# Attention scores in four row tiles of the array instead of eight half-width tiles

**Trace summary.** One profiled execution on the slowest core, in us unless ns is written; L12 is line 12 of the kernel. 1 busy time (PEld: TensorE's weight loads), 2 busy tenths in 40 slices (PEclk: granted clock), 3 DMA queues, 4 the chain that ended last, 5 costly groups with the idle time before them and its releaser, 6 DMA issues.

```text
span 442.7 us, 12750 instructions
## 1 busy us (share of the span) xinstructions
PE 398.4 (90%) x4968; PEld 301.7 (68%) x4968; DVE 274.5 (62%) x679; ACT 280.3 (63%) x813; POOL 222.0 (50%) x245
## 2 busy tenths in 40 slices
PE   4999997899999999999949999999999998999860
PEld 3896755577777677768737677767777775875640
DVE  0135466457766776687535776778569767565446
ACT  0333788676678677767727677867787768566222
POOL 0400366224557654774346654774388437723553
PEclk9999999999999999999979999999999999899995
DMA  8973103300041304230330303230323002410112
GB/s 259 401 270 124 48 5 122 138 4 3 1 161 59 114 1 133 81 120 2 105 110 12 110 0 135 78 120 1 121 93 121 2 30 73 166 50 1 49 47 95
DMA packets 19231, 39.48 MB, mean 89 GB/s; under 512 B 1865, under 2 KB 5449, under 8 KB 18151
## 3 DMA queue, kind: packets, MB, share of 16 engines
q1 hardware_dynamic: 18599, 37.72, 24.9%
q10 hardware_dynamic: 576, 0.96, 0.8%
HBM read 26.49 MB, written 8.39 MB: 79 GB/s over the span
## 4 chain that ended last, share of the span: by engine, by line
PE 76%; DVE 9%; ACT 6%; issue 4%; DMA 4%; SPq 1%; POOL 0%; DVEq 0%; ACTq 0%
PE ps_q L879 20%; PE ps_out L944 17%; PE ps_t L904 12%; PE ps_s L893 7%; PE ps_pv L919 6%; PE ps_out L840 4%; ACT prob L490 3%; PE ps_s L816 3%; PE ps_s L959 2%; DMA raw<-in_w0k 2%; DVE sm L677 1%; ACT pt L499 1%; DVE mx L670 1%; PE ps_pv L816 1%; DVE y L699 1%
## 5 line engine op out<-in xcount | busy, mean ns | idle before, releaser
L354 POOL TENSOR_TENSOR prob<-prob,rc 128x308 f32<-128x308 f32 x128 | 92.1, 724 | 170.7 <-DVE rc L679 169.4
L490 ACT ACTIVATE prob<-ps_s,mx 128x77 f32<-128x77 f32 x512 | 120.8, 327 | 0.7 <-DVE mx L670 0.7
L499 ACT ACTIVATE pt<-ps_t 77x512 f32<-77x512 f32 x128 | 76.2, 595 | 68.1 <-PE ps_t L904 67.6
L670 DVE TENSOR_REDUCE mx<-ps_s 128x4 f32<-128x308 f32 x128 | 54.7, 470 | 53.7 <-PE ps_s L893 53.7
L904 PE MATMUL ps_t<-ident,prob 128*77 128x128 f32 x512 | 80.8, 281 | 3.9 <-ACT pt L499 3.3
L677 DVE TENSOR_REDUCE sm<-prob 128x4 f32<-128x308 f32 x128 | 59.8, 467 | 38.7 <-ACT prob L490 38.5
L904 PEld LDWEIGHTS ps_t<-ident,prob 128*77 128x77 f32 x512 | 62.7, 149 | 24.0 <-issue 9.0
L879 PE MATMUL ps_q<-x_h,wq_h 128*128 128x512 f32 x128 | 55.0, 429 | 0.0
L879 PE MATMUL ps_q<-x_h,wq_l 128*128 128x512 f32 x128 | 54.2, 424 | 0.0
L333 POOL TENSOR_TENSOR x_l<-x_raw,x_h 128x512 fp32r<-128x512 f32 x32 | 41.1, 1287 | 21.5 <-ACT x_h L443 21.5
L893 PEld LDWEIGHTS ps_s<-k1T,q 32*64 32x64 f32 x2048 | 26.5, 132 | 36.2 <-issue 30.0
(11 more groups left out here) (111 smaller groups left out, 605.6 us busy)
## 6 DMA issues: line engine op xcount, KB each, us to landing
x_raw<-in_xT SPq DMA_DIRECT2D x8, 1024.0 KB, 6.8
y<-in_x SPq DMA_DIRECT2D x28, 256.0 KB, 2.7
out<-y SPq DMA_DIRECT2D x28, 256.0 KB, 2.0
p_b<-p_a SPq DMA_DIRECT2D x8, 154.0 KB
mask_sb<-in_mask SPq DMA_DIRECT2D x7, 154.0 KB, 6.4
raw<-in_w0k SPq DMA_DIRECT2D x2, 512.0 KB, 6.7
raw<-in_w0q SPq DMA_DIRECT2D x2, 512.0 KB, 10.4
raw<-in_w0v SPq DMA_DIRECT2D x1, 1024.0 KB, 12.9
```

What stands on the lines that cost most here:

```text
L354: nc.gpsimd.tensor_tensor(ap, ap, wide(rc[:, k % 2, h], KEYS), ALU.mult).then_inc(prob_done, 1)
L490: e = nc.scalar.activation(prob[:, k % 2, h, t], ps_s[:, h, t * KEYS:(t + 1) * KEYS], ACT.Exp, bias=mx[:, k % 2, h, t:t + 1])
L499: nc.scalar.activation(pt[:, h], ps_t[0:KEYS, :], ACT.Copy).then_inc(pt_ready, 1)
L670: nc.vector.reduce_max(mx[:, k % 2, h], ps_s[:, h, 0:TILES * KEYS].rearrange("p (t k) -> p t k", k=KEYS), AX_X, negate=True).then_inc(max_ ...
```

**Timings so far.**

| | before |
|---|---|
| median of 3 runs | 444.42 us (442.5 to 444.43) |
| the profiled execution | 444.52 us, span 442.7 us |
| TensorE matmuls busy (PE) | 398.4 us, 90% of the span, 4968 records |
| TensorE weight loads busy (PEld) | 301.7 us, 68% |
| VectorE / ScalarE / GpSimd busy | 274.5 / 280.3 / 222.0 us |
| granted TensorE clock, mean | 0.976 of full speed |
| share of TensorE in the chain that ended last | 76% |

**Task.**

```python
# first attention
scores = einsum('bsd,btd->bst', q, k); scores = where(mask == 0, NEG, scores)
x = einsum('bst,btd->bsd', softmax(scores), v) + x
# second attention: Q, K, V in 16 heads of 32 channels
scores = einsum('bhqd,bhkd->bhqk', Q, K) / sqrt(32)      # the change acts here
context = einsum('bhqk,bhkd->bhqd', softmax(scores), V)
out = layernorm(context @ W_o.T + b_o + x) * gamma + beta
```

**Change tried.** The loop over the two halves of a 128-row tile goes. One score matmul now takes all 128 query rows of a tile as weights, 32 channels by 128 columns, and writes all 128 partitions of its bank. A unit has 4 tiles x 4 heads = 16 score matmuls instead of 32; sources, targets, waits and everything else stay.

```diff
                 for t in range(TILES):
-                    for r in range(0, P, P // 2):
-                        for h in range(GROUP_HEADS):
-                            rows_of = slice(h * HEAD_DIM, (h + 1) * HEAD_DIM)
-                            mm = nc.tensor.matmul(ps_s[r:r + P // 2, h, t * KEYS:(t + 1) * KEYS],
-                                                  q[rows_of, k % 2, t * P + r:t * P + r + P // 2],
-                                                  k1T[rows_of, g, b % 2 * KEYS:(b % 2 + 1) * KEYS], start=True, stop=True)
+                    for h in range(GROUP_HEADS):
+                        rows_of = slice(h * HEAD_DIM, (h + 1) * HEAD_DIM)
+                        mm = nc.tensor.matmul(ps_s[:, h, t * KEYS:(t + 1) * KEYS], q[rows_of, k % 2, t * P:(t + 1) * P],
+                                              k1T[rows_of, g, b % 2 * KEYS:(b % 2 + 1) * KEYS], start=True, stop=True)
                 mm.then_inc(s_done, 1)
```

**After the run.** The kernel now needs 0.68% more time.

The changed kernel is slower, by less than forecast: 447.16 us (median of 20 runs, 443.35 to 454.28) against 443.00 us (20 runs, 440.92 to 444.97). The ratio is 1.0068 with a 95% interval of 1.0042 to 1.0095, some 3 us. The ratio leaves out four runs of the changed kernel above 450 us, so it is smaller than that of the medians. The profiled execution took 444.57 us, its span is 442.8 us.

A forecast was written before the change was run, and what follows sets the result against it. TensorE was taken to bound the kernel, with score stages becoming bound by weight loads: 0.23 us a unit, 7.4 us in 32 units, 6.6 us after waits, so 444.4 + 6.6 = 451.0 us, range 439.0 to 459.0.

The forecast's parts named there:

- The load becomes the limit: Score stage: a 128-column load, some 116 ns, no longer hides under a pass of at most 73 ns; eight take 0.93 us.
- The size of that term: Score stage: 0.93 us of loads against 0.70 us of issue now, 0.23 us a unit, 7.4 us in 32 units.
- The loss reaches the end: TensorE, 76% of the chain: almost all a score stage loses reaches the end, 6.6 of 7.4 us.
- The step that failed: Sum for the whole kernel: 7.4 us of loads, a little under waits, so 444.4 + 6.6 = 451.0 us.
- its rival: Score stage: held by instruction count, falls to eight 73 ns passes, 0.58 us; 440.6 us; chance of over 0.5% faster 0.22.
- loads and passes of a tile would not overlap at all: Score stage: a pass costs 189 ns, the stage 1.51 us, the time about 470 us; called unlikely, no chance of its own.

**Why the prediction was right in its direction and wrong in its size.**

The main cause of the outcome: each weight load of the scores now has 128 instead of 64 columns, and a score stage, with eight loads one after the other in each of four row tiles (32 channels by 128 columns of the array), is bound by them. A usual score stage takes 1.06 instead of 0.88 us, 5.8 us in 32 units; about half of it comes back, because the halved number of instructions shortens TensorE's waits for instruction blocks. What is left is a ratio of 1.0068 (1.0042 to 1.0095), some 3 us; measured again on another set of runs it was 1.0086 (1.0054 to 1.0118).

- **The load becomes the limit: right.** The forecast took 116 ns for a load of 128 columns, worked out from loads of 32, 64 and 128 columns that lasted 109, 132 and 190 ns. Measured were steps of about 113 ns from one load of a row tile to the next. With 96 weight columns in the changed kernel the steps fell to 86 ns and the stage to 0.85 us; with 48 instead of 77 moving columns the stage stayed at 1.04 us. The Trainium skill, "TensorE: Matmul & The Clock Gate", section "LDWEIGHTS (loading the stationary operand)", puts a load at its columns divided by 1.2, in ns, whatever its rows. By that, an estimate is 107 ns for 128 columns and 80 ns for 96, and the steps measured here agree within 6 ns; the record of a single load is longer, 190 and 167 ns.
- **The size of that term: close, in part by luck.** Forecast were 0.23 us a unit, 7.4 us in all, of which 6.6 us would show; measured are 0.18 us and 5.8 us. The forecast set eight loads of 116 ns, 0.93 us, against the 0.70 us that the loads before were busy without the last one's own length. Measured in the same way, the loads of the changed stage are busy for 0.98 - 0.19 = 0.79 us, for the most part because eight loads have seven steps between them, not eight. The 0.70 us came from the mean over all units, which also holds stalled ones; a usual stage gives 0.80 - 0.13 = 0.67 us. And the last load's own length grew by 0.06 us, which the forecast left out. The first error made the term 0.14 us too large, the other two 0.09 us too small.
- **The loss reaches the end: right, once the waits for instructions are out of the way.** With the first layer's scores put into half the instructions in both kernels, the change of the scores alone cost 443.78 - 438.53 = 5.25 us of the 5.8 us (the intervals of the two ratios leave it open from about 3 to 6.5 us).
- **The step that failed: the sum books nothing for the halved instructions, so the loss of the stages was to reach the end almost whole (6.6 us) where 3 us came.** The forecast named the instructions only in its rival, as a limit on every stage. They act elsewhere, and the profile of the kernel before had a sign of it: 7.4 us in which TensorE waited for nothing visible ("issue") ahead of the score matmuls. In that kernel, six score stages behind the first layer's 128 short matmul records stopped on the way, 1.20 to 1.92 us instead of 0.88 us, and went on 1.3 to 1.5 us after a 16 KB block of instructions had landed. With the first layer's scores in 64 records a block the stalls went and the kernel took 438.53 us (ratio 0.9898, 0.9871 to 0.9925), with its score matmuls untouched. The change removes 2048 instructions and with them those six stalls: 8.64 us became 6.36 us, and two waits where the program's loop returns for its second pass fell from 5.77 to 4.43 us.
- **The changed kernel still waits.** In some executions it waits for instructions as well: one profile has 3.0 us of such waits inside the first layer's scores, another has none. Taking half of the first layer's score instructions out was worth 2.7 us to it (446.46 to 443.77 us on one chip). So 5.25 us of loads, less the 4.4 us that the kernel before lost to instructions, plus 2.7 us that the changed kernel still loses, gives 3.5 us, near the measured 3.0 us. That the sum closes shows only that the runs agree with one another, as each of its terms is a difference of two of the four kernels.
- **The rivals.** That the stage would get faster, bound by eight passes of 73 ns, is ruled out by the longer stage, which hardly moved with 48 instead of 77 moving columns. That loads and passes of a tile would not overlap at all, 189 ns a pass, is ruled out by steps of 113 ns.

That the clock made the difference is not borne out: where the changed kernel was measured again, the mean granted clock was 0.972 of full speed for both kernels.

Open: the changed kernel's runs scatter more, up to 449.19 us without the four above 450 us, those of before to 444.97 us. The granted clock goes along with that in part only: 0.978 of full speed at 443.35 us and 0.965 at 449.19 us, but 0.979 at 448.87 us in the repeated measurement. Whether the waits for instructions bring the clock down, or something else does, was not tried.

**What to carry to other kernels.**

Before small matmuls are packed into fewer, wider tiles, compare the load of the new width with the pass that has to hide it: with 77 moving float32 columns a load of 64 columns hid in the first layer's scores (2.36 us a block, and 2.35 us with loads of 32 columns), and loads of 96 and 128 columns set the steps of a score stage (86 and 113 ns). A run of many short matmuls is also paid in instructions, and the bill can come in the stage behind it: look for an "issue" gap in the middle of a run without waits, and for an instruction packet that lands shortly ahead of its end. Where a wider tile keeps the stage's length, as 64 instead of 32 columns did in the first layer's scores, it is the better place to save instructions.

**What the runs showed that was not expected.**

- TensorE waits for its own instructions in straight-line code, not only at the loop's return. The first layer's 128 records with their 128 loads are 256 instructions in about 2.35 us. The Trainium skill, "Runtime: NRT & Kernel Launch", section "Instruction fetch mechanics", says that the sequencer refills in blocks of 16 KiB, 256 instructions, while it works on the one at hand, and that the cost of crossing a block is mostly hidden. The packets agree (42 of 0.69 MB in all, 16 KB each, and eight fewer with 2048 instructions fewer); the cost does not: single waits of up to 1.92 us stand in these traces, and 4.4 us of a 443 us kernel went with 512 fewer matmul records and as many loads.
- The stall moves. With the same program, one execution stalls in a stage and another doesn't, so a single profile can show a change at a price (here about 1.6 us in the stages) that the timed runs do not confirm.
